# Moving the collection of y two steps later on VectorE in a 9x9 log-polar convolution

## Chip, cores, metric

The kernel runs on one core of a Trainium2 chip. The metric is the device time of one execution in microseconds (us), taken as the median of several runs.

## The reference

x is (32, 256, 28, 28) in fp32. Cut to what matters:

```python
xp = log_pooling(x)        # 12 fixed averages of x over bins of a 9x9 neighbourhood
out = conv(xp, w_conv1)    # 256 -> 256 channels, 4x3 bins each
out = out + conv(x, w_center) + b_center
mean, var = out.mean((0, 2, 3)), out.var((0, 2, 3))
out = (out - mean) * rsqrt(var + 1e-5) * gamma + beta
return relu(out + x)
```

The bins are two rings of six angles each. So each output pixel is a sum over channels of 12 pooled values and the centre, and the batch statistics need all 32 images before any output can be finished.

## The kernel before

The 256 channels are two halves of 128 partitions, c = 0 and c = 1. The work of the first phase is a loop over 32 images and, in each, the two input halves; s = 2 * image + c counts the half images. "Even half" is c = 0 and "odd half" c = 1 below. Every engine runs its own program in a fixed, hand-written order, tied to the others by semaphores that count upwards.

**VectorE** makes, for each half, sums and differences of shifted x (d03, inner, row2, row3, ends, row3v, box4, box3), and from these three pairs of pooled planes (`pooled`, L482 and L490). All matmul data is split in a high part, rounded by ScalarE, and a low part, the rest, taken by VectorE with a subtraction: for `inner` in `inner_split` (L530 and L544), for `pooled` in `pooled_split` (`lo_of_pooled`, L498). `pooled` has two slots, `pooled_split` three (one per pair), `inner_split` one. Two short pieces collect an image's result y from PSUM in `y_stage`: `take_middle(image - 1)` early in the next image's even half, and `take_y(image - 1)` (L460) later in that half, with two additions that need all matmuls of the image (`pooled_done`). Each raises `y_ready`.

**ScalarE** writes the high parts (`split_inner`, L321; `split_pooled`, L331). `split_inner(s)` waits for VectorE's operands (`v_ready`) and until TensorE has left the inner stage of the half before (`inner_done`), since it writes the one `inner_split` over. It also copies a middle result out of PSUM (`copy_m1`) and takes the sums for the statistics (`measure`, which waits for `y_ready`).

**TensorE** has three stages in each half: the middle matmuls (36, L643), which accumulate in banks of their own; the inner stage (24, L655 to L664), which in an even half starts new sums in the banks that take_y reads, and so waits

```python
                        if c == 0:
                            pe.wait_ge(y_ready, CH * image + FREE)
```

that is, until take_y of the image before is through; and the pooled stage (72, L665), three pairs, each waiting for its `pooled_lo_ready` and raising `pooled_done`. Each product is three matmuls (L625 to L627): high by high, high by low weight, low by high weight.

**SP's queue** loads x of the next image, half by half, as soon as VectorE has raised `x_used`, and then stores `y_stage` to DRAM. After the last image the scale and shift of the normalisation are computed, and a second phase reloads y and x, scales, adds, applies relu and stores. Its buffers lie over those of the first phase, and its first loads are released one group after another as TensorE and VectorE finish with them.

The changed function is VectorE's `image_steps`:

Of the kernel before, what the change touches and what calls it, by code (L numbers as in the profile page):

```python
# [7 lines left out]
def conv_bn_relu_program(nc, x, w_raw, b_center, gamma, beta, out, y_dram):  # L8
# [53 lines left out]
    with ctx:  # L62
# [6 lines left out]
        def view(buf, first, *dims):  # L69
            whole = buf[:, :]  # L70
            return bass.AP(whole.tensor, whole.offset + first, [list(whole.ap[0]), *map(list, dims)])
# [137 lines left out]
        def wait_from_one(engine, semaphore, count):  # L209
            if isinstance(count, int) and count <= 0:  # L210
                return
            engine.wait_ge(semaphore, count)
# [188 lines left out]
        def _(dve):  # L401
# [33 lines left out]
            def lo_of_weights(c, groups):  # L435
                for g in groups:
                    a, b, raw, factor = GROUPS[g]
                    dve.wait_ge(w_hi_ready, c * len(GROUPS) + g + 1)
                    if raw is None:
                        source = view(y_stage, 0, (1, (b - a) * CHANNELS))  # L440
                    else:
                        source = view(w_stage, (c * RAW + raw) * CHANNELS, (1, (b - a) * CHANNELS))
                    hi, hi_at = w_part(c, 0, a)
                    lo, lo_at = w_part(c, 1, a)
                    nc.vector.scalar_tensor_tensor(
                        out=view(lo, lo_at, (1, (b - a) * CHANNELS)), in0=source, scalar=factor,
                        in1=view(hi, hi_at, (1, (b - a) * CHANNELS)).bitcast(F32),
                        op0=ALU.mult, op1=ALU.subtract).then_inc(w_lo_ready, 1)

            def take_middle(image):  # L450

                dve.wait_ge(m1_copied, image + 1)
                wait_from_one(dve, y_saved, 16 * image)
                wait_from_one(dve, y_measured, MOMENTS * image)
                m2 = view(acc, (MBANK + CH) * BANK, (BANK, CH), (PITCH, U), (1, H))
                m1 = view(m1_copy, 0, (HALF, CH), (H, U), (1, H))
                add(view(y_stage, 0, (HW, CH), (2 * H, U), (1, H)), m2, m1)
                sub(view(y_stage, H, (HW, CH), (2 * H, U), (1, H)), m1, m2).then_inc(middle_taken, 1)

            def take_y(image):  # L460
                dve.wait_ge(pooled_done, PAIRS * CH * (image + 1))
                dve.wait_ge(middle_taken, image + 1 + FREE)
                for o in range(CH):
                    y = view(y_stage, o * HW, (H, 2), (2 * H, U), (1, H))
                    add(y, view(acc, 2 * o * BANK, (BANK, 2), (H, U), (1, H)), y).then_inc(y_ready, 1)
# [13 lines left out]
            def pooled_slot(c, j):  # L479
                return (PAIRS * c + j) % 2 * PAIR  # L480
# [17 lines left out]
            def lo_of_pooled(s, c, j):  # L498
                dve.wait_ge(pooled_hi_ready, PAIRS * s + j + 1)
                sub(view(pooled_split, (2 * j + 1) * PAIR, (1, PAIR)), view(pooled, pooled_slot(c, j), (1, PAIR)),  # L500
                    view(pooled_split, 2 * j * PAIR, (1, PAIR)).bitcast(F32)).then_inc(pooled_lo_ready, 1)

            def image_steps(image, first=False, second=False):
                for c in range(CH):
                    s = CH * image + c

                    def columns(first_column, step, n, *more):
                        return view(x_pad, c * X_PAD + (first_column + 2) * H, *more, (step * H, n), (1, H))

                    dve.wait_ge(x_loaded[c], 16 * (image + 1))  # L510
                    wait_from_one(dve, inner_lo_ready, 2 * s)
                    sub(view(d03, 1, (U * TALL, 2), (TALL, U), (1, H)),
                        columns(-1, 2, U, (H, 2)), columns(1, 2, U, (H, 2))).then_inc(d_ready, 1)
                    add(view(inner, D1 + 1, (PITCH, U), (1, H)), columns(0, 2, U), columns(1, 2, U))
                    sub(view(inner, D2 + 1, (PITCH, U), (1, H)), columns(1, 2, U), columns(0, 2, U))
                    dve.wait_ge(d_ready, s + 1)
                    add(view(inner, VD, (HALF, 2), (H, U), (1, H)),
                        view(d03, 0, (U * TALL + 1, 2), (TALL, U), (1, H)),
                        view(d03, 1, (U * TALL + 1, 2), (TALL, U), (1, H))).then_inc(v_ready, 1)
                    if first:  # L520
                        lo_of_weights(c, range(INNER_GROUPS))
                    if c == 0 and not first:
                        take_middle(image - 1)

                    wait_from_one(dve, pooled_ready, PAIRS * s)
                    add(view(row2, ROW2_H + 4, (ROW2_H, W + 1), (1, H)), columns(-1, 1, W + 1),
                        columns(0, 1, W + 1)).then_inc(row2_ready, 1)

                    dve.wait_ge(inner_hi_ready, 2 * s + 1)
                    sub(view(inner_split, INNER, (1, SD)), view(inner, 0, (1, SD)),  # L530
                        view(inner_split, 0, (1, SD)).bitcast(F32)).then_inc(inner_lo_ready, 1)

                    dve.wait_ge(row2_ready, s + 1)
                    add(view(row3, 1, (ROW3_H, W + 2), (1, H)), view(row2, 4, (ROW2_H, W + 2), (1, H)),
                        columns(0, 1, W + 2)).then_inc(row3_ready, 1)
                    add(view(ends, 2, (ENDS_H, W), (1, H)), columns(-2, 1, W), columns(2, 1, W))\
                        .then_inc(ends_ready, 1)

                    dve.wait_ge(row3_ready, s + 1)
                    add(view(row3v, 2, (ROW3V_H, W + 2), (1, H + 1)), view(row3, 0, (ROW3_H, W + 2), (1, H + 1)),  # L540
                        view(row3, 1, (ROW3_H, W + 2), (1, H + 1))).then_inc(row3v_ready, 1)

                    dve.wait_ge(inner_hi_ready, 2 * s + 2)
                    sub(view(inner_split, INNER + SD, (HALF, 2), (H, U), (1, H)),  # L544
                        view(d03, 2, (U * TALL - 2, 2), (TALL, U), (1, H)),
                        view(inner_split, SD, (HALF, 2), (H, U), (1, H)).bitcast(F32)).then_inc(inner_lo_ready, 1)

                    if first:
                        lo_of_weights(c, range(FIRST_OUTER_GROUP - 1, len(GROUPS)))
                        if c == 0:  # L550
                            transform_weights(1)

                    dve.wait_ge(ends_ready, s + 1)
                    nc.vector.sem_inc(x_used, 1)
                    dve.wait_ge(row3v_ready, s + 1)
                    add(view(box4, 0, (BOX4_H, W + 2), (1, H + 3)), view(row3v, 0, (ROW3V_H, W + 2), (1, H + 3)),
                        view(row3v, 2, (ROW3V_H, W + 2), (1, H + 3))).then_inc(box4_ready, 1)
                    add(view(box3, 1, (BOX3_H, W + 2), (1, H + 2)), view(row3v, 1, (ROW3V_H, W + 2), (1, H + 2)),
                        view(row3, 1, (ROW3_H, W + 2), (1, H + 2))).then_inc(box3_ready, 1)

                    dve.wait_ge(box4_ready, s + 1)
                    pooled_sums(s, c, 0, box4, 0, 4 * BOX4_H + 3, BOX4_H, row2, 0, 5 * ROW2_H + 8, ROW2_H)
                    dve.wait_ge(box3_ready, s + 1)
                    pooled_sums(s, c, 1, box3, 4, 4 * BOX3_H - 4, BOX3_H, row2, 8, 5 * ROW2_H - 8, ROW2_H)
                    lo_of_pooled(s, c, 0)
                    if c == 0 and not first:
                        take_y(image - 1)
                    short_sum(s, c, 0)
                    short_sum(s, c, 1).then_inc(pooled_ready, 1)
                    lo_of_pooled(s, c, 1)  # L570
                    lo_of_pooled(s, c, 2)
                    if second and c == 0:
                        make_pivot()
# [3 lines left out]
            dve.wait_ge(zeroed, ZEROED)  # L577
            transform_weights(0)
            image_steps(0, first=True)
            image_steps(1, second=True)  # L580
            with dve.Fori(2, IMAGES) as image:
                image_steps(image)
# [135 lines left out]
```

## Time and profile before

| | |
|---|---|
| median of 3 runs | 1658.74 us (1658.73 to 1658.78) |
| profiled execution, its own time | 1658.78 us |
| its span in the profile | 1657.0 us |
| VectorE busy | 1526.6 us, 92% |
| TensorE matmuls busy | 1480.0 us, 89% |
| TensorE weight loads busy | 1477.1 us, 89% |
| ScalarE busy | 640.4 us, 39% |
| mean granted TensorE clock | 0.951 |

Times in the profile count from the start of the span. A busy share is an average over the whole span; the loop over the images ends at about 1505 us, and behind it TensorE has nothing to do. A matmul counts as busy from its start to its modelled end, and the next one starts before that end, so matmul starts and not durations give TensorE's pace. On VectorE too an instruction's start to start is a little less than its duration where the next one follows without a wait.

### The profile page before, as it was taken

Reading aid. Unit: us, or ns where it says so; the run is one execution under the profiler, and the core shown is the slowest. Engines: PE = TensorE matmul, PEld = TensorE weight load, DVE = VectorE, ACT = ScalarE, POOL = GpSimd, SP = SyncE. Lnnn points to the kernel's source line nnn. Section 1 sums busy time; section 2 is a strip of 40 time slices with the busy share of each in tenths; the row PEclk is TensorE's granted clock in tenths of the full one; section 3 lists DMA queues with packets and bytes.
Section 4 is the critical chain, followed back from the end, with each engine's and each line's share of the span. In section 5 each row is a group of like instructions: output and inputs, shape, how many; then the busy total and the mean of one; then the engine's idle time right before and its main releaser. Section 6 shows DMA issues by size and latency. Waiting matters only on the chain.

```text
span 1657.0 us, 21919 instructions
## 1 busy us (share of the span) xinstructions
PE 1480.0 (89%) x8468; PEld 1477.1 (89%) x8468; DVE 1526.6 (92%) x1455; ACT 640.4 (39%) x689; POOL 2.7 (0%) x21
## 2 busy tenths in 40 slices
PE   6899999999999999999999999999999999992000
PEld 6899999999999999999999999999999999992000
DVE  8999999999999999999999999999999999996323
ACT  3234343343343443334333344333443343434423
POOL 0000000000000000000000000000000000000000
PEclk8999999999999999999999999999999999996555
DMA  2011111001111011110111111111001111049999
GB/s 112 20 35 33 39 39 39 18 30 39 39 39 39 29 39 39 39 37 11 39 39 39 39 31 37 39 39 39 14 34 39 39 39 39 29 189 420 425 424 383
DMA packets 28616, 129.54 MB, mean 78 GB/s; under 512 B 3521, under 2 KB 3521, under 8 KB 28609
## 3 DMA queue, kind: packets, MB, share of 16 engines
q1 hardware_dynamic: 23744, 103.77, 17.5%
q10 hardware_dynamic: 4864, 25.69, 3.7%
q8 instruction: 2, 0.03, 0.0%
q14 instruction: 6, 0.04, 0.0%
HBM read 78.88 MB, written 50.58 MB: 78 GB/s over the span
## 4 chain that ended last, share of the span: by engine, by line
PE 83%; DVE 6%; SPq 5%; DMA 3%; issue 1%; ACT 1%; ACTq 0%; DVEq 0%
PE acc L625 28%; PE acc L627 28%; PE acc L626 28%; SPq L266 3%; DMA phase<-x 2%; SPq L263 2%; DVE pooled L402 1%; DMA out<-phase 1%; DVE pooled_split L403 1%; DVE inner_split L403 1%; DVE row L402 1%; ACT phase L394 0%; DVE inner L402 0%; DVE y_stage L402 0%; DMA w_stage<-w_raw 0%
## 5 line engine op out<-in xcount | busy, mean ns | idle before, releaser
L334 ACT ACTIVATE pooled_split<-pooled 128x1456 fp32r<-128x1456 f32 x192 | 273.5, 1425 | 678.4 <-DVE pooled L402 669.0
L403 DVE TENSOR_TENSOR pooled_split<-pooled,pooled_split 128x1456 fp32r<-128x1456 f32 x192 | 315.1, 1668 | 0.3 <-ACT pooled_split L334 0.3
L625 PE MATMUL acc<-pooled_split,w_first 128*128 128x364 f32 x768 | 253.6, 330 | 2.7 <-DVE pooled_split L403 2.7
L625 PE MATMUL acc<-pooled_split,w_outer 128*128 128x364 f32 x768 | 252.3, 329 | 1.0 <-DVE pooled_split L403 1.0
L626 PE MATMUL acc<-pooled_split,w_first 128*128 128x364 f32 x768 | 252.6, 329 | 0.0
L627 PE MATMUL acc<-pooled_split,w_first 128*128 128x364 f32 x768 | 252.4, 329 | 0.0
L626 PE MATMUL acc<-pooled_split,w_outer 128*128 128x364 f32 x768 | 252.2, 328 | 0.0
L627 PE MATMUL acc<-pooled_split,w_outer 128*128 128x364 f32 x768 | 251.9, 328 | 0.0
L625 PE MATMUL acc<-inner_split,w_first 128*128 128x406 f32 (+1 forms) x640 | 222.5, 348 | 17.5 <-DVE inner_split L403 11.1
L627 PE MATMUL acc<-inner_split,w_first 128*128 128x406 f32 (+1 forms) x640 | 222.4, 348 | 0.0
L625 PE MATMUL acc<-inner_split,w_inner 128*128 128x406 f32 (+1 forms) x640 | 221.2, 346 | 1.1 <-DVE inner_split L403 1.1
L626 PE MATMUL acc<-inner_split,w_first 128*128 128x406 f32 (+1 forms) x640 | 221.8, 347 | 0.0
L627 PE MATMUL acc<-inner_split,w_inner 128*128 128x406 f32 (+1 forms) x640 | 221.1, 345 | 0.0
L626 PE MATMUL acc<-inner_split,w_inner 128*128 128x406 f32 (+1 forms) x640 | 220.5, 344 | 0.0
L402 DVE TENSOR_TENSOR pooled<-box,row 128x1456 f32<-128x1456 f32 x128 | 208.2, 1668 | 0.0
L324 ACT ACTIVATE inner_split<-inner 128x1600 fp32r<-128x1600 f32 x64 | 98.8, 1543 | 187.4 <-DVE inner L402 139.3
L625 PEld LDWEIGHTS acc<-pooled_split,w_first 128*128 128x128 f32 x768 | 144.4, 188 | 3.0 <-DVE pooled_split L403 3.0
L625 PEld LDWEIGHTS acc<-pooled_split,w_outer 128*128 128x128 f32 x768 | 144.3, 188 | 1.4 <-DVE pooled_split L403 1.4
L626 PEld LDWEIGHTS acc<-pooled_split,w_first 128*128 128x128 f32 x768 | 144.4, 188 | 0.0
L627 PEld LDWEIGHTS acc<-pooled_split,w_first 128*128 128x128 f32 x768 | 144.4, 188 | 0.0
L627 PEld LDWEIGHTS acc<-pooled_split,w_outer 128*128 128x128 f32 x768 | 144.4, 188 | 0.0
L626 PEld LDWEIGHTS acc<-pooled_split,w_outer 128*128 128x128 f32 x768 | 144.4, 188 | 0.0
(82 smaller groups left out, 2124.2 us busy)
## 6 DMA issues: line engine op xcount, KB each, us to landing
x_pad<-x SPq DMA_DIRECT2D x64, 392.0 KB, 3.4
y_dram<-y_stage SPq DMA_DIRECT2D x31, 784.0 KB, 5.1
phase<-y_dram SPq DMA_DIRECT2D x30, 784.0 KB, 28.5
phase<-x SPq DMA_DIRECT2D x30, 784.0 KB, 30.7
out<-phase ACTq DMA_DIRECT2D x30, 784.0 KB, 15.9
w_stage<-w_raw SPq DMA_DIRECT2D x2, 896.0 KB, 6.8
out<-x_pad ACTq DMA_DIRECT2D x2, 784.0 KB, 20.1
w_stage<-w_raw SPq DMA_DIRECT2D x2, 768.0 KB, 8.3
```

The costliest lines, as they stand in the source:

```text
L263: sp.dma_start(y_slot(d), y_dram[tail_image(round_, d)]).then_inc(tail_loaded[d], 16)
L266: sp.dma_start(x_slot_whole(d), x[tail_image(round_, d)].rearrange("p c w h -> p c (w h)"))\
L324: nc.scalar.activation(view(inner_split, 0, (1, SD)), view(inner, 0, (1, SD)), ACT.Copy)\
L334: nc.scalar.activation(view(pooled_split, 2 * j * PAIR, (1, PAIR)), view(pooled, (PAIRS * c + j) % 2 * PAIR, (1, PAIR)), ACT.Copy)\
L402: add = lambda out_, a, b: nc.vector.tensor_tensor(out_, a, b, ALU.add)
L403: sub = lambda out_, a, b: nc.vector.tensor_tensor(out_, a, b, ALU.subtract)
L625: nc.tensor.matmul(place, hi_w, hi_in, start=start, stop=False)
L626: nc.tensor.matmul(place, lo_w, hi_in, start=False, stop=False)
L627: return nc.tensor.matmul(place, hi_w, lo_in, start=False, stop=stop)
```

## The change

The call of `take_y(image - 1)` and its condition move within VectorE's order of an even half. Before, take_y stands behind `lo_of_pooled(s, c, 0)` and ahead of both short sums. After, it stands behind the short sums and `lo_of_pooled(s, c, 1)`, and ahead of `lo_of_pooled(s, c, 2)`. Odd halves, the first image and the last take_y, behind the loop, stay as they are.

```diff
                     lo_of_pooled(s, c, 0)
-                    if c == 0 and not first:
-                        take_y(image - 1)
                     short_sum(s, c, 0)
                     short_sum(s, c, 1).then_inc(pooled_ready, 1)
                     lo_of_pooled(s, c, 1)
+                    if c == 0 and not first:
+                        take_y(image - 1)
                     lo_of_pooled(s, c, 2)
```

## Rows read from the trace of the kernel before

**Rows 1.** The page, busy time by engine (us, share of span, instructions).

```profile
PE 1480.0 (89%) x8468; PEld 1477.1 (89%) x8468; DVE 1526.6 (92%) x1455; ACT 640.4 (39%) x689; POOL 2.7 (0%) x21
```

**Rows 2.** Image loop: us, PE PEld DVE ACT POOL busy, granted clock, DMA share, GB/s.

```profile
400.00:800.00 400.00, 400.00 (x2299) 399.89 (x2299) 393.44 (x365) 158.15 (x169) 0.00 (x0) 1.00 0.11 35
```

**Rows 3.** Waits over the span: who waited for whom, us in total, times, longest.

```profile
ACT inner_split L324 <- PE acc L627: 48.1, 14, 3.4
...
PE acc L625 <- DVE y_stage L402: 6.4, 2, 5.2
```

**Rows 4.** Timeline of TensorE, images 1 and 2: start, duration, instruction, [idle before].

```profile
83.57 0.70 PE L625 MATMUL acc<-inner_split,w_first 128*128 128x392 f32 x1 [5.22 <-DVE y_stage L402]
...
89.41 0.33 PE L625 MATMUL acc<-pooled_split,w_first 128*128 128x364 f32 x1
...
132.36 0.44 PE L625 MATMUL acc<-inner_split,w_first 128*128 128x392 f32 x1 [1.15 <-DVE y_stage L402]
...
136.75 0.33 PE L625 MATMUL acc<-pooled_split,w_first 128*128 128x364 f32 x1
...
159.76 0.33 PE L625 MATMUL acc<-pooled_split,w_outer 128*128 128x364 f32 x1
```

**Rows 5.** Timeline of TensorE, end of image 30 and image 31.

```profile
1445.52 0.33 PE L625 MATMUL acc<-pooled_split,w_outer 128*128 128x364 f32 x1
...
1464.15 0.34 PE L625 MATMUL acc<-inner_split,w_first 128*128 128x392 f32 x1
...
1491.43 0.33 PE L625 MATMUL acc<-pooled_split,w_outer 128*128 128x364 f32 x1
```

**Rows 6.** Timeline of VectorE, image 2 and image 31.

```profile
130.46 1.84 DVE L402 TENSOR_TENSOR y_stage<-acc,y_stage 128x784 f32<-128x784 f32 x2
...
1447.35 1.82 DVE L403 TENSOR_TENSOR inner_split<-inner,inner_split 128x1600 fp32r<-128x1600 f32 x1
...
1459.58 1.84 DVE L402 TENSOR_TENSOR y_stage<-acc,y_stage 128x784 f32<-128x784 f32 x2
```

**Rows 7.** Timeline of ScalarE, image 15's odd and image 31's even half.

```profile
735.49 1.54 ACT L324 ACTIVATE inner_split<-inner 128x1600 fp32r<-128x1600 f32 x1 [2.37 <-DVE inner L402]
...
1445.77 1.54 ACT L324 ACTIVATE inner_split<-inner 128x1600 fp32r<-128x1600 f32 x1 [3.44 <-PE acc L627]
```

**Rows 8.** Timeline of VectorE, image 15, both halves, and into image 16.

```profile
713.84 1.82 DVE L403 TENSOR_TENSOR inner_split<-inner,inner_split 128x1600 fp32r<-128x1600 f32 x1
...
724.48 1.67 DVE L403 TENSOR_TENSOR pooled_split<-pooled,pooled_split 128x1456 fp32r<-128x1456 f32 x1
726.06 1.85 DVE L402 TENSOR_TENSOR y_stage<-acc,y_stage 128x784 f32<-128x784 f32 x2
727.83 1.73 DVE L402 TENSOR_TENSOR pooled<-box,ends 128x728 f32<-128x728 f32 x2
729.48 3.25 DVE L403 TENSOR_TENSOR pooled_split<-pooled,pooled_split 128x1456 fp32r<-128x1456 f32 x2
...
737.07 1.83 DVE L403 TENSOR_TENSOR inner_split<-inner,inner_split 128x1600 fp32r<-128x1600 f32 x1 [0.69 <-ACT inner_split L324]
...
747.71 1.67 DVE L403 TENSOR_TENSOR pooled_split<-pooled,pooled_split 128x1456 fp32r<-128x1456 f32 x1
749.42 1.75 DVE L402 TENSOR_TENSOR pooled<-box,ends 128x728 f32<-128x728 f32 x2
751.08 3.25 DVE L403 TENSOR_TENSOR pooled_split<-pooled,pooled_split 128x1456 fp32r<-128x1456 f32 x2
...
759.65 1.82 DVE L403 TENSOR_TENSOR inner_split<-inner,inner_split 128x1600 fp32r<-128x1600 f32 x1
```

**Rows 9.** The tile y_stage: ScalarE's statistics, ns min/median/max.

```profile
L350 ACT ACTIVATE m_copy<-y_stage,minus_pivot x128: 929/948/961, 91.5 to 1507.9; 128x784 f32<-128x784 f32 x128
```

**Rows 10.** Stretches behind TensorE's waits of image 1 and image 2, columns as in rows 2.

```profile
83.57:86.70 3.13, 3.13 (x10) 3.13 (x11) 3.13 (x4) 1.42 (x1) 0.00 (x0) 0.50 0.00 0
...
132.40:137.00 4.60, 4.60 (x26) 4.60 (x27) 4.60 (x4) 2.88 (x4) 0.00 (x0) 1.00 0.00 0
```

## The prediction

> **What bounds the kernel now.** I read five views, in this order. The page's busy shares come first [rows 1]: VectorE 92%, TensorE 89%, so VectorE looks like the bound. A stretch of the image loop says otherwise [rows 2]: from 400 to 800 us TensorE is busy for 400.00 us, its weight loads for 399.89, VectorE for 393.44. In the loop TensorE has no gap, and VectorE is close behind. Then the waits over the span [rows 3]: TensorE waits for y_stage twice only, 6.4 us in all, and ScalarE waits 14 times for TensorE before it writes inner_split. These two waits, at the two ends of one loop of dependences, decide the case.
>
> To see how they lie I followed the images through the timelines, engine by engine. I write T for the start of TensorE's inner stage in an even half (c = 0, L655 to L664), the stage that must wait for take_y of the image before. The first two rows of [rows 4] are its two waits: image 1 at 83.57 and image 2 at 132.36. After that T follows TensorE's own work: image 31 has T = 1464.15 [rows 5], so 29 images took 1464.15 - 132.36 = 1331.79 us, 45.92 each. VectorE's take_y runs just ahead of T: in image 31 it ends at 1459.58 + 1.84 = 1461.42 [rows 6], 2.73 us before T. That is the whole spare time at the end of the run; in image 2 it was nothing (take_y ended at 132.30, T = 132.36).
>
> The other end: late in the run VectorE is already held back by TensorE. TensorE leaves the inner stage of image 30's odd half at 1445.52 [rows 5]; ScalarE, which waited 3.44 us for that, writes inner_split from 1445.77 [rows 7], and VectorE takes its low part from 1447.35 [rows 6]. There is one inner_split, so VectorE can't run further ahead.
>
> **The change, part by part.** No instruction is added or dropped; take_y's two additions go behind short_sum twice and lo_of_pooled(1).
>
> *How much later take_y ends.* All from image 15 [rows 8]. Now: lo_of_pooled(0) starts at 724.48, take_y at 726.06 (1.58 later), the short sums at 727.83. After: lo_of_pooled(0), then directly the short sums. That order stands in every odd half already: 747.71 to 749.42 is 1.71 us, 0.13 more than 1.58, since the short sums wait for pooled_lo_ready of the instruction just ahead. Then 749.42 to 751.08 = 1.66 for the sums, and 1.58 for lo_of_pooled(1) before the next may start (the row of two, 3.25, is two of 1.67 less an overlap of 0.09). So take_y starts and ends 1.71 + 1.66 + 1.58 - 1.58 = 3.37 us later. The bounds: 3.24 if the 0.13 doesn't appear, 3.5 if the additions overlap less with their new neighbours.
>
> The Trainium skill (VectorE: DVE Perf Modes, section The DRAIN you can't avoid) says that a semaphore between two Vector instructions costs nothing extra. The odd halves' 0.13 us disagrees. By the rule the delay would be 3.24, and the sum below 29 x 0.13 + 0.13 = 3.9 us lower, some 1681.9.
>
> *What the short sums and lo_of_pooled(1) gain.* They come 1.77 us earlier, and so does ScalarE's split of pair 2. Nobody waits for them: TensorE has no wait on pooled_split in the loop. Worth 0. ScalarE's statistics of the first y half (measure, two passes of 0.95 us [rows 9] and a short read of the sum behind each) start later, when take_y's first addition ends, 0.9 us before its second, and must end before ScalarE's next inner_split, 4.7 us after take_y (worked out below). Worth 0. The copy of y to DRAM is issued from SP's queue behind two loads of x that wait for the odd half, later than take_y in either order. Worth 0 but in the last image, whose copy lies 2.7 us later against TensorE and has over 10 us until the next loads can start.
>
> *The start.* In images 1 and 2 T waits for take_y, so it moves with it: image 2's T goes to 132.36 + 3.37 + 0.13 (the short sums' wait of image 1 is before it too) = 135.86. Image 1's wait of 5.2 grows to 8.6 us. It already ends with the granted clock at 0.50 for 3.1 us [rows 10]; if the clock stays low longer, image 2's wait of 1.15 us hides as much.
>
> *The loop, where the cost is.* After the change take_y is the last thing T waits for, and the way back closes a cycle over one image:
> - from T, just after a wait, to the end of the next odd half's inner stage: 159.76 - 132.36 = 27.40 [rows 4];
> - to ScalarE's inner_split: 1445.77 - 1445.52 = 0.25;
> - to VectorE's low part of it: 1447.35 - 1445.77 = 1.58;
> - from there to take_y's end: 727.91 - 713.84 = 14.07 in image 15 [rows 8], and the same in image 31 [rows 6]; with the delay, 17.44;
> - from its end to T: 132.36 - 132.30 = 0.06.
>
> Sum: 27.40 + 0.25 + 1.58 + 17.44 + 0.06 = 46.73 us, where TensorE alone needs 45.92. Before the change the same sum is 43.36, which is why T doesn't wait there. So TensorE waits about 0.8 us in each image.
>
> Is this cycle the longest? VectorE's own way from take_y's end to the next even low part: the next odd inner_split can start when TensorE leaves the even inner stage, 0.06 + (136.75 - 132.36) + 0.25 = 4.70 after take_y's end; VectorE's operands for it are there 4.34 after (735.49 less the last low part's start at 729.48 + 1.58, less 0.08 of overlap [rows 7, 8]), so TensorE decides by 0.36. Then 1.58, and 759.65 - 737.07 = 22.58 to the next even low part [rows 8]: 28.86. Through TensorE it is 0.06 + 27.40 + 0.25 + 1.58 = 29.29. The second is longer, by 0.43. Two nested cycles, then: 46.73, and 28.86 + 17.44 = 46.30 should the first be shorter than I think. Both are over 45.92.
>
> *Sum.* T of image 31: 135.86 + 29 x 46.73 = 1491.03, against 1464.15: 26.88 later. Behind its wait TensorE needs 27.40 instead of 27.28 (1491.43 - 1464.15 [rows 5]) for the next stretch: 0.12. VectorE's lead over TensorE in the last half is the same to 0.2 us, so the tail, in which output and reloads fill the DMA engines, moves as a whole. The profiled execution took 1658.78 us (1657.0 span), 0.04 over the median: 1658.78 + 27.00 = 1685.8, and 1685.7 beside the median.
>
> **Rivals.**
> 1. *Paid once.* T slips by 3.4 us in the first images, and after that VectorE's lead carries it, as its lead grew by 0.1 us an image in the trace (take_y from 130.46 to 1459.58 [rows 6] is 45.83 an image against T's 45.92): 1658.7 + 3.5 = 1662.2. For it speaks that take_y is off TensorE's path in 29 of 31 images; against it, that a larger lead is just what inner_split doesn't allow. It needs a cycle under 45.92, 0.81 less than mine.
> 2. *The inner cycle alone*, 46.30, if ScalarE gets inner_split 0.43 us sooner in even halves than summed: 3.5 + 29 x 0.38 + 0.1 = 14.6 more, 1673.3.
> 3. *The clock.* Each image's wait of 0.8 us lets TensorE's clock fall to 1.2 GHz (granted 0.50). After image 1's 5.2 us wait it did, and the inner stage took 89.41 - 83.57 = 5.84 us instead of 136.75 - 132.36 = 4.39 in image 2 [rows 4]; 1.45 us in each of 29 images is 42 more: 1728. Against it: after 1.15 us in image 2 it stayed at 1.00 [rows 10]. The Trainium skill (TensorE: Matmul & The Clock Gate, section HAM oscillation) tells of kernels that pay such a fall in every pass of their loop; the trace so far bears out only the fall after the long wait.
> 4. *Not slower.* The spare time hides the move. T has 2.73 us over take_y in image 31; a take_y that ends at most 43.36 + x = 45.92, x = 2.56 us, later costs nothing in the loop, and the first two images' shift of as much gives 1661.3, within 0.2%. For this the two instructions moved past would have to take 2.56, not 3.24 by their rows: their place on the engine would have to hold 0.7 us of slack, and VectorE shows no idle time there.
> 5. *Faster*: if pooled pairs 1 and 2 were late for TensorE, having them 1.77 us earlier would pay up to that in each image. TensorE waits for neither after image 0.
>
> **How the numbers follow.** My cycle 0.80, the inner cycle 0.06, paid once 0.05, not slower by slack 0.03, the clock 0.04, faster 0.02. A measurement of this kernel can tell about 0.2% (3.3 us) from no change. For the likeliest case the unknowns are the 0.13 (3.9 us over all), the 0.12 behind a wait (3.5 us if short waits don't cost it) and about as much upward: 1678 to 1692. Reaching some way to the inner cycle: 1674 to 1692. Paid once lies on the 0.2% line and is split between same and slower: faster 0.02, same 0.05, slower 0.93.
>
> **What the new profile would show.** T waits for y_stage in each of images 1 to 31, 0.7 to 0.9 us in the loop, some 24 us beside image 1's 8.6; images 46.7 apart. take_y starts directly behind lo_of_pooled(1). VectorE waits for ScalarE's inner_split in both halves: about 1.05 us in odd ones (0.69 now [rows 8]) and 0.4 in even ones. The low part of pair 0 starts 1.71 before the short sums in both halves. The clock stays at 1.00 after image 1. I am wrong if images stay 45.9 apart, if TensorE's waits stop after a few images, or if they come with a clock of 0.50.

## The result and the profile after

The changed kernel takes 1685.98 us (median of 4 runs, 1685.67 to 1686.25) against 1658.76 us before: a ratio of 1.0164, 95% interval 1.0146 to 1.0181. It is 27.2 us slower; the forecast was 1685.7. The profiled execution took 1686.6 us, 0.6 over the median. Its first weights came late: VectorE's first `d` starts at 10.15 us in it, 9.16 before, so times of the new trace are about 1.0 us later from the start on.

The page's busy shares hardly move (compare [rows 1]), its chain of work that ended last does:

```profile
PE 1489.2 (88%) x8468; PEld 1476.5 (88%) x8468; DVE 1531.3 (91%) x1455; ACT 645.3 (38%) x689; POOL 2.7 (0%) x21
...
PE 50%; DVE 27%; issue 11%; SPq 5%; ACT 4%; DMA 3%; DVEq 0%; ACTq 0%
```

The chain before:

```profile
PE 83%; DVE 6%; SPq 5%; DMA 3%; issue 1%; ACT 1%; ACTq 0%; DVEq 0%
```

TensorE's share of that chain falls from 83% to 50%, and VectorE and ScalarE together have 31% of it where they had 7%. The stretch of the loop that [rows 2] shows, with the same columns:

```profile
400.00:800.00 400.00, 395.20 (x2261) 392.08 (x2261) 387.21 (x360) 155.15 (x166) 0.00 (x0) 1.00 0.10 33
```

TensorE is no longer busy throughout, and did 2261 matmuls where it did 2299, at the same clock of 1.00. VectorE lost 6 us of busy time there as well: both wait for each other. The waits over the span, for those of [rows 3]:

```profile
ACT inner_split L324 <- PE acc L627: 200.7, 60, 3.4
...
DVE inner_split L403 <- ACT inner_split L324: 42.2, 60, 1.1
...
PE acc L625 <- DVE y_stage L402: 25.0, 31, 8.6
```

Both ends of the cycle wait in nearly every pass: TensorE for y in 31 images (2 before), ScalarE for TensorE in 60 halves (14 before). TensorE's timeline, images 1, 2, then 30 and 31 (for [rows 4] and [rows 5]):

```profile
87.89 0.69 PE L625 MATMUL acc<-inner_split,w_first 128*128 128x392 f32 x1 [8.58 <-DVE y_stage L402]
...
136.81 0.45 PE L625 MATMUL acc<-inner_split,w_first 128*128 128x392 f32 x1 [0.95 <-DVE y_stage L402]
...
1445.06 0.45 PE L625 MATMUL acc<-inner_split,w_first 128*128 128x392 f32 x1 [0.54 <-DVE y_stage L402]
...
1472.45 0.33 PE L625 MATMUL acc<-pooled_split,w_outer 128*128 128x364 f32 x1
...
1491.78 0.44 PE L625 MATMUL acc<-inner_split,w_first 128*128 128x392 f32 x1 [0.53 <-DVE y_stage L402]
```

With T again for the start of TensorE's inner stage in an even half, T of image 2 to T of image 31 is 1491.78 - 136.81 = 1354.97 us, 46.72 an image. Image 31's pass, on ScalarE (for [rows 7]):

```profile
1472.71 1.54 ACT L324 ACTIVATE inner_split<-inner 128x1600 fp32r<-128x1600 f32 x1 [3.43 <-PE acc L627]
```

and on VectorE (for [rows 6] and [rows 8]):

```profile
1474.28 1.82 DVE L403 TENSOR_TENSOR inner_split<-inner,inner_split 128x1600 fp32r<-128x1600 f32 x1 [0.34 <-ACT inner_split L324]
...
1484.93 1.67 DVE L403 TENSOR_TENSOR pooled_split<-pooled,pooled_split 128x1456 fp32r<-128x1456 f32 x1
1486.63 1.74 DVE L402 TENSOR_TENSOR pooled<-box,ends 128x728 f32<-128x728 f32 x2
1488.29 1.67 DVE L403 TENSOR_TENSOR pooled_split<-pooled,pooled_split 128x1456 fp32r<-128x1456 f32 x1
1489.88 1.84 DVE L402 TENSOR_TENSOR y_stage<-acc,y_stage 128x784 f32<-128x784 f32 x2
```

The whole cycle can be read off these rows: T 1445.06, inner stages done 1472.45 (27.39), ScalarE 1472.71 (0.26), VectorE's low part 1474.28 (1.57), take_y's end 1489.88 + 1.84 = 1491.72 (17.44), T 1491.78 (0.06). Sum 46.72.

### The profile page after: what moved, and what is told of

Same layout as the page of the kernel before. It is cut to its first block, busy times and chain, and to the rows that moved or that the text cites. A ratio compares the mean times of both kernels' runs of the same rounds, so it can differ in the third digit from the quotient of the medians.

```text
span 1684.8 us, 21919 instructions
## 1 busy us (share of the span) xinstructions
PE 1489.2 (88%) x8468; PEld 1476.5 (88%) x8468; DVE 1531.3 (91%) x1455; ACT 645.3 (38%) x689; POOL 2.7 (0%) x21
## 4 chain that ended last, share of the span: by engine, by line
PE 50%; DVE 27%; issue 11%; SPq 5%; ACT 4%; DMA 3%; DVEq 0%; ACTq 0%
PE acc L625 17%; PE acc L627 16%; PE acc L626 16%; DVE pooled_split L403 6%; DVE pooled L402 6%; DVE inner_split L403 5%; SPq L266 3%; ACT inner_split L324 3%; DVE box L402 2%; DVE y_stage L402 2%; DVE row L402 2%; DMA phase<-x 2%; SPq L263 2%; DMA out<-phase 1%; ACT phase L394 0%
## 5 line engine op out<-in xcount | busy, mean ns | idle before, releaser
L625 PEld LDWEIGHTS acc<-inner_split,w_first 128*128 128x128 f32 x640 | 121.6, 190 | 47.3 <-DVE y_stage L402 35.4
L403 DVE TENSOR_TENSOR inner_split<-inner,inner_split 128x1600 fp32r<-128x1600 f32 x64 | 116.8, 1824 | 42.2 <-ACT inner_split L324 42.2
L625 PEld LDWEIGHTS acc<-pooled_split,w_first 128*128 128x128 f32 x768 | 144.4, 188 | 2.7 <-DVE pooled_split L403 2.7
L350 ACT ACTIVATE m_copy<-y_stage,minus_pivot 128x784 f32<-128x784 f32 x128 | 121.3, 948 | 64.7 <-DVE y_stage L402 50.1
L625 PEld LDWEIGHTS acc<-pooled_split,w_outer 128*128 128x128 f32 x768 | 144.3, 188 | 1.4 <-DVE pooled_split L403 1.4
L626 PEld LDWEIGHTS acc<-pooled_split,w_first 128*128 128x128 f32 x768 | 144.4, 188 | 0.0
```

The costliest lines, as they stand in the source:

```text
L350: nc.scalar.activation(m1_copy[:, :], view(y_stage, o * HW, (1, HW)), function, bias=minus_pivot[:, o:o + 1], accum_out=sums[:, bass.ds((k ...
L403: sub = lambda out_, a, b: nc.vector.tensor_tensor(out_, a, b, ALU.subtract)
L625: nc.tensor.matmul(place, hi_w, hi_in, start=start, stop=False)
L626: nc.tensor.matmul(place, lo_w, hi_in, start=False, stop=False)
```

## The experiments

Each is a change of one of the two kernels, timed beside the kernel before, whose median in these sessions was 1658.83 to 1659.06 us. In the diffs, lines marked - and + are against the kernel named.

**Is it the cycle? A second inner_split** (against the changed kernel; the waits and the last image's order are adapted, and the tail's first loads wait for TensorE's leave of image 30):

```diff
+            with nc.sbuf_tensor("w_stage", [P, size], F32) as w_stage:
+                pass
+            w_stage_r = phase1.enter_context(nc.sbuf_tensor("w_stage_r", [P, size], F32R))
...
+        def split_of(s_c, plain):
+            return inner_split if plain or s_c == 0 else w_stage_r
...
-                wait_from_one(act, inner_done, s)
+                wait_from_one(act, inner_done, free)     # s - 1 in the loop
```

> The changed kernel with a second inner_split (odd halves of images 1 to 30 use it, in the room of w_stage), so that ScalarE waits for TensorE's inner stage of two halves ago and not of the last. Theory A (a cycle from take_y over TensorE's inner stages and the single inner_split back to take_y, 46.73 us an image): the cycle is gone, images fall back to VectorE's own pace, 45.82 + 0.13 = 45.95 us, and only the shift of the start stays: 1658.8 + 3.5 + 0.9 + at most 0.8 for the last image, which goes back to one buffer: 1663 to 1664.5. Rival B (VectorE's own order became the bound, its instructions in the new order simply take 46.7 us an image): no change, 1685 to 1687, images 46.7 apart.

Measured: 1664.94 us (5 runs, 1664.44 to 1665.31), ratio 1.0037 (1.0022 to 1.0051). T in images 29 and 30:

```profile
1376.75 0.35 PE L640 MATMUL acc<-inner_split,w_first 128*128 128x392 f32 x1
...
1422.70 0.35 PE L640 MATMUL acc<-inner_split,w_first 128*128 128x392 f32 x1
```

45.95 an image, the number expected, and no wait shown ahead of T in images 3 to 30 (0.69 us in image 31, which goes back to one buffer). The order on VectorE is the changed kernel's, yet 21 of the 27 us are gone: rival B falls, VectorE's own order costs 45.95 and not 46.7. The total is 0.4 us over the range given.

**Is there a threshold? take_y at three places** (against the changed kernel):

```diff
                     short_sum(s, c, 1).then_inc(pooled_ready, 1)
+                    [behind_sums: take_y here]
                     lo_of_pooled(s, c, 1)
-                    [take_y of the changed kernel]
                     lo_of_pooled(s, c, 2)
+                    [behind_lo2: take_y here]
```

> take_y between the short sums and lo_of_pooled(1), so 1.79 us later than in the kernel before (1.71 + 1.66 - 1.58) in place of 3.37. Theory A: the cycle is 43.36 + 1.79 = 45.15 us, under TensorE's 45.92, so nothing in the loop; the start shifts by 1.8 to 1.9: 1660.6, within 1660 to 1661.5. Rival C (the cost grows with the delay from the first microsecond, 27.2 us for 3.37): 1658.8 + 14.5 = 1673.

Measured: 1661.83 us (10 runs, 1661.61 to 1662.79), ratio 1.0018 (1.0009 to 1.0028), 0.3 over the range and 11 under rival C. T goes from 134.27 in image 2 to

```profile
1466.61 0.36 PE L625 MATMUL acc<-inner_split,w_first 128*128 128x392 f32 x1
```

in image 31, 45.94 an image: VectorE's own pace, some 0.13 more than before, had just passed TensorE's 45.92. T stands 0.14 us behind take_y's end in images 3 to 31, too close for a wait to show. I had left those 0.6 us out.

> take_y behind lo_of_pooled(2), 4.95 us later than in the kernel before. Theory A: the cycle is 43.36 + 4.95 = 48.31 us an image, 2.39 over TensorE's own: 1658.8 + 5.1 + 29 x 2.39 + 0.1 = 1733, within 1729 to 1737, and the granted clock stays at 1.00 behind waits of 2.4 us. Rival C (in proportion to the delay): 1658.8 + 40 = 1699. Rival D (waits of this length let the clock fall in each image): 1.4 us more in each, 1774.

Measured: 1748.69 us (4 runs, 1747.87 to 1749.35), ratio 1.0542 (1.0525 to 1.0560): 12 us over the range. Images 15, 16, 29 and 30:

```profile
773.88 0.45 PE L625 MATMUL acc<-inner_split,w_first 128*128 128x392 f32 x1 [2.13 <-DVE y_stage L402]
...
822.20 0.45 PE L625 MATMUL acc<-inner_split,w_first 128*128 128x392 f32 x1 [2.13 <-DVE y_stage L402]
...
1454.98 0.45 PE L625 MATMUL acc<-inner_split,w_first 128*128 128x392 f32 x1 [2.13 <-DVE y_stage L402]
...
1504.87 0.45 PE L625 MATMUL acc<-inner_split,w_first 128*128 128x392 f32 x1 [2.13 <-DVE y_stage L402]
```

The first two are 48.32 us apart, the cycle as summed. The last two are 49.89 apart. The stretches behind the first and the third (columns as in [rows 2]):

```profile
773.90:778.00 4.10, 4.10 (x23) 4.10 (x24) 3.56 (x5) 1.25 (x4) 0.00 (x0) 1.00 0.00 0
1455.00:1460.90 5.90, 5.90 (x24) 5.90 (x25) 3.56 (x5) 1.25 (x4) 0.00 (x0) 0.71 0.00 0
```

Behind the same wait of 2.13 us the granted clock stayed at 1.00 once and averaged 0.71 the other time, where the 24 matmuls took 1.55 us more. That happened in 8 of the 29 images 2 to 30 (first in image 4, last in image 29), 12.4 us in all; a longer cold stretch in image 1, and first weights 0.4 us late, put T of image 2 at 139.56, 2.1 later than the rows gave. So rival D, which I had put at all images or none, holds in part. Rival C falls: from 1.79 to 3.37 to 4.95 us of delay the cost goes 3.0, 27.2, 89.9.

**Which wait carries it? TensorE's wait by output half** (against the changed kernel; FREE is 2 so that the count stays positive):

```diff
-                            pe.wait_ge(y_ready, CH * image + FREE)
+                            pe.wait_ge(y_ready, CH * image + FREE - CH + o + 1)
```

> The changed kernel with TensorE's wait for y_stage split: the inner stage's first output half (12 matmuls, 2.2 us) waits for take_y's first addition only, the second half for the second. Theory A: T comes 0.88 us earlier in the cycle, 46.73 - 0.88 = 45.85 us, under VectorE's own 45.95 and TensorE's 45.92, so the loop's cost is gone and the start's shift is 2.6 instead of 3.5: 1658.8 + 2.6 + 0.9 = 1662.3, within 1661.3 to 1663.3. Rival E (the price is in VectorE's order or in ScalarE's waits, not in TensorE's wait for y): no change, 1686.

Measured: 1661.81 us (10 runs, 1661.73 to 1663.31), ratio 1.0017 (1.0008 to 1.0027). T of images 2 and 31:

```profile
134.95 0.44 PE L625 MATMUL acc<-inner_split,w_first 128*128 128x392 f32 x1
...
1467.09 0.34 PE L625 MATMUL acc<-inner_split,w_first 128*128 128x392 f32 x1
```

That is 45.94 an image. Removing 0.88 us from the cycle gives back 24.2 of 27.2 us. Rival E falls.

**The 0.13 us** (against the changed kernel, even halves alone):

```diff
                     lo_of_pooled(s, c, 0)
+                    lo_of_pooled(s, c, 1)
                     short_sum(s, c, 0)
                     short_sum(s, c, 1).then_inc(pooled_ready, 1)
-                    lo_of_pooled(s, c, 1)
                     take_y ...
```

> The changed kernel, but in even halves lo_of_pooled(1) stands ahead of the short sums, so that an instruction lies between lo_of_pooled(0) and the short sums that wait for it; take_y still stands behind both. Theory A with the row of 0.13 us for that wait: the delay is 3.24, the cycle 46.60, and the total 3.9 us under the changed kernel's 1686.0: 1682.1. By the rule that a semaphore between two Vector instructions costs nothing extra: no change, 1686.0.

Measured: 1682.15 us (4 runs, 1681.88 to 1682.31), 3.8 under the changed kernel. On VectorE in image 30:

```profile
1433.98 3.25 DVE L403 TENSOR_TENSOR pooled_split<-pooled,pooled_split 128x1456 fp32r<-128x1456 f32 x2
1437.15 1.74 DVE L402 TENSOR_TENSOR pooled<-box,ends 128x728 f32<-128x728 f32 x2
1438.81 1.85 DVE L402 TENSOR_TENSOR y_stage<-acc,y_stage 128x784 f32<-128x784 f32 x2
```

From 1433.98 to 1438.81 it is 4.83, where the changed kernel has 1489.88 - 1484.93 = 4.95.

**The other direction, for a faster kernel** (against the kernel before: take_y ahead of `add(view(box4, ...` or, in ahead_of_pooled, ahead of the first pooled_sums):

```diff
+                    if c == 0 and not first:
+                        take_y(image - 1)
                     dve.wait_ge(row3v_ready, s + 1)
                     add(view(box4, ...
...
                     lo_of_pooled(s, c, 0)
-                    if c == 0 and not first:
-                        take_y(image - 1)
```

> take_y moved the other way, ahead of box4 and box3, 6.8 us earlier than in the kernel before. Theory A: images 1 and 2 no longer wait 5.2 and 1.15 us for y; TensorE is then held by VectorE's inner_split of image 1's odd half (3.9 us of room there in the kernel before, less 0.2), and in image 2 it gains the 1.15 as well: T of image 2 some 4.9 us earlier; in the loop the short sums directly behind lo_of_pooled(0) make VectorE's own pace 45.95 against TensorE's 45.92, up to 0.9 us back. 1658.8 - 4.9 + 0.6 = 1654.5, within 1653.5 to 1656. Rival F (take_y so early waits for the last matmuls of the image before, and VectorE loses that time in each image): 1659 or more, images over 46 us.

> take_y ahead of the pooled sums, behind the boxes, 4.8 us earlier than in the kernel before. Theory A: in image 1 T follows take_y at 78.8 instead of TensorE's own 78.2, which the wait for the odd half's inner_split hides; so the same as with take_y ahead of the boxes, 1654.5, within 1653.5 to 1656. Rival F gives less of a wait here than ahead of the boxes, so a time below it.

Measured: 1660.16 us (11 runs, 1659.95 to 1660.93), ratio 1.0008 (0.9998 to 1.0017), and 1660.22 us (11 runs), ratio 1.0008 (0.9999 to 1.0017). Both expectations missed by 4 us and more. The matmuls did end sooner, at 1500.1 instead of 1503.5 us, and the loop's images were 45.92 apart, with no wait of take_y for the matmuls, so rival F is not it either. The time was lost behind the loop. SP's queue can't issue a group of the tail's loads before VectorE's last low part, and VectorE, 0.13 us an image slower, raised it at 1491.1 instead of 1487.9:

```profile
1477.00:1487.50 10.50, 10.50 (x60) 10.49 (x58) 10.47 (x10) 2.85 (x2) 0.00 (x0) 1.00 0.89 350
1487.50:1491.20 3.70, 3.70 (x24) 3.70 (x24) 3.70 (x4) 2.13 (x2) 0.00 (x0) 1.00 0.22 92
```

This is ahead_of_boxes around 1490 us (DMA share and GB/s are the last two columns): a hole of 3.7 us in transfers, where the kernel before had a share of 1.02:

```profile
1487.90:1491.20 3.30, 3.30 (x20) 3.30 (x19) 1.85 (x2) 0.27 (x1) 0.00 (x0) 1.00 1.02 426
```

> take_y ahead of the boxes, and in all halves lo_of_pooled(1) ahead of the short sums, so that these never stand directly behind the instruction they wait for. The kernel with take_y ahead of the boxes alone ended its matmuls 3.4 us sooner and took 1.1 us longer: VectorE, at its own 45.93 us an image, ended its last low part at 1491.1 in place of 1487.9, and with it came the release of the tail's next loads (1491.20 for 1487.89). Theory A with that tail: VectorE's pace is 45.82 - 0.13 = 45.69, so it runs ahead again until the single inner_split stops it, 15.7 us ahead of TensorE's end as in the kernel before, TensorE ends at 1500, and the tail moves as a whole: 1659.0 - 3.5 = 1655.5, within 1654.5 to 1656.5. Rival G (the tail's time hangs on something else than VectorE's last low part): 1660 as with take_y ahead of the boxes alone.

> The kernel before with only lo_of_pooled(1) put ahead of the short sums in all halves, take_y where it was. VectorE is 0.13 us an image faster, which only brings it to the single inner_split's stop sooner; TensorE's waits in images 1 and 2 stay. Theory A: no change, 1659.0, within 0.5. If VectorE's pace were what sets the end, 3 to 4 us less.

The diff leaves take_y out: in lo1_all_ahead it stands ahead of the boxes, in lo1_all_before between `lo_of_pooled(s, c, 0)` and `lo_of_pooled(s, c, 1)`.

```diff
                     lo_of_pooled(s, c, 0)
+                    lo_of_pooled(s, c, 1)
                     short_sum(s, c, 0)
                     short_sum(s, c, 1).then_inc(pooled_ready, 1)
-                    lo_of_pooled(s, c, 1)
                     lo_of_pooled(s, c, 2)
```

Measured: 1753.03 us and 1753.49 us (5 runs each), ratios 1.0567 and 1.0569. Both expectations are off by 94 us and more, for a reason that the trace shows at once. VectorE, lo1_all_before:

```profile
700.34 1.74 DVE L402 TENSOR_TENSOR pooled<-box,ends 128x728 f32<-128x728 f32 x2
703.57 1.67 DVE L403 TENSOR_TENSOR pooled_split<-pooled,pooled_split 128x1456 fp32r<-128x1456 f32 x1 [1.49 <-ACT pooled_split L334]
```

lo_of_pooled(1) has stood between the short sums and lo_of_pooled(2), and its 1.6 us covered ScalarE's split of pair 2 between them. Moved ahead, it left VectorE idle for 1.49 us in every half: 65 waits, 95.7 us. In lo1_first take_y had stood there in its stead, in even halves, and the odd halves were unchanged. These two kernels tell nothing of the tail.

They do bear on rival D. In lo1_all_before T waits for y too, in images 29 and 30:

```profile
1457.25 0.45 PE L625 MATMUL acc<-inner_split,w_first 128*128 128x392 f32 x1 [2.64 <-DVE y_stage L402]
...
1463.19 0.33 PE L625 MATMUL acc<-pooled_split,w_first 128*128 128x364 f32 x1
...
1506.09 0.44 PE L625 MATMUL acc<-inner_split,w_first 128*128 128x392 f32 x1 [1.09 <-DVE y_stage L402]
...
1510.47 0.33 PE L625 MATMUL acc<-pooled_split,w_first 128*128 128x364 f32 x1
```

In image 29 the granted clock averaged 0.71 from 1457.3 to 1463.1, and the stage took 5.94 us in place of 4.38. That happened in 11 of the 18 images with a wait of 2.64 to 2.66 us, and it cost nothing: all images stayed 48.82 to 48.85 apart, VectorE's pace, and TensorE's next wait was shorter by what it had lost.

> The kernel before with take_y's first addition ahead of the boxes, its second where take_y stood (so it still separates lo_of_pooled(0) from the short sums), and TensorE's wait for y split by output half as in wait_by_half. Theory A: VectorE's pace and its end stay; the second addition ends when it did, but TensorE has the first 12 matmuls (2.2 us) of image 1's and image 2's inner stage done by then, so everything from image 2 on comes 2.2 us sooner; loop 45.92 us an image. The tail's first loads come with TensorE's end, and VectorE's last low part at 1487.4 is still in time: 1659.0 - 2.2 = 1656.8, within 1655.5 to 1658. Rival G2 (the tail hangs on VectorE's last low part alone): 1658.6.

```diff
+                    if c == 0 and not first:
+                        take_y(image - 1, (0,))
                     dve.wait_ge(row3v_ready, s + 1)
...
                     lo_of_pooled(s, c, 0)
                     if c == 0 and not first:
-                        take_y(image - 1)
+                        take_y(image - 1, (1,))
...
-                            pe.wait_ge(y_ready, CH * image + FREE)
+                            pe.wait_ge(y_ready, CH * image + FREE - CH + o + 1)
```

Measured: 1667.46 us (5 runs, 1667.34 to 1668.93), ratio 1.0054 (1.0040 to 1.0067), slower by 8.5 where 2.2 faster was expected. Image 29 on VectorE:

```profile
1371.06 0.97 DVE L402 TENSOR_TENSOR y_stage<-acc,y_stage 128x784 f32<-128x784 f32 x1 [0.30 <-PE acc L629]
...
1378.74 0.97 DVE L402 TENSOR_TENSOR y_stage<-acc,y_stage 128x784 f32<-128x784 f32 x1
```

The two additions now span 8.65 us. The first can't start before TensorE leaves the image before, the second must be through before TensorE's second 12 matmuls. With 0.13 us ahead of the additions and 0.06 behind them that is 8.84 us; in ahead_of_boxes, without these waits, TensorE takes 8.67 from its last matmul's end to the same place. So the two ends just overlap, and images are 46.20 apart (T at 1377.46 and 1423.66 in images 29 and 30). A cycle again, and I had checked only one end of it.

**The tail's order** (against ahead_of_boxes):

```diff
-            sp.wait_ge(pooled_lo_ready, PAIRS * CH * IMAGES)
-            load_places(AFTER_FIRST, AFTER_SUMS)
             sp.wait_ge(inner_done, CH * IMAGES)
-            load_places(AFTER_SUMS, AFTER_INNER)
+            load_places(AFTER_SUMS + 1, AFTER_INNER)
+            sp.wait_ge(pooled_lo_ready, PAIRS * CH * IMAGES)
+            load_places(AFTER_FIRST, AFTER_SUMS + 1)
```

> take_y ahead of the boxes as in ahead_of_boxes, and on SP's queue five of the tail's loads (places 17 to 21, over inner_split and w_inner), which need only TensorE's last inner stage (1488.0 there), put ahead of those that need VectorE's last low part (1491.1 there). In ahead_of_boxes the DMA engines were 22% busy from 1487.5 to 1491.2. If that gap is what took back the 3.4 us that the matmuls ended sooner: 1660.2 - 3.1 = 1657, within 1656.3 to 1658. Rival G3 (the tail hangs on the matmuls' end and what follows from it, and the gap doesn't matter): 1660.2, or 1655.6 if something else was lost.

Measured: 1657.07 us (11 runs, 1656.66 to 1657.81) against 1659.02, ratio 0.9988 (0.9979 to 0.9997). The same stretches:

```profile
1487.50:1491.20 3.70, 3.70 (x24) 3.70 (x23) 3.70 (x3) 2.14 (x2) 0.00 (x0) 1.00 0.73 253
1491.20:1497.00 5.80, 5.80 (x37) 5.80 (x36) 1.85 (x3) 0.00 (x0) 0.00 (x0) 1.00 1.02 426
```

The hole is mostly filled, and 3.1 us are back. Of the 4.5 us that ahead_of_boxes lost behind the loop some 1.5 stay unexplained. This is the fastest version of the study, 1.9 us (0.12%) under the kernel before. How it would do without take_y's move was not tried; in the kernel before, VectorE's last low part comes before TensorE's last inner stage, so the swap has nothing to fill there.

## Why the prediction was right, and where its steps were off

*The delay of take_y.* Forecast 3.37. After: lo_of_pooled(0) to take_y is 4.95, less 1.58, so 3.37, with 1.70 for the step that holds the 0.13. Held. The Trainium skill (VectorE: DVE Perf Modes, The DRAIN you can't avoid) says, from a chain of eight tensor_copy, that a semaphore between Vector instructions costs nothing extra. This case disagrees: lo1_first, in which another instruction stands in between, was 3.8 us faster, and the 29 images by 0.13 give that number. Here the measurement decides.

*The cycle.* Forecast 46.73, measured 46.72, every term within 0.01. Its link over inner_split was cut and its link over y shortened, one at a time (two_inner_splits, wait_by_half), and the cost in the loop went both times. That VectorE's own way is shorter by 0.43 shows in the wait of 0.34 us ahead of its low part in even halves.

*The start.* T of image 2 was to be 135.86; less the late first weights it is 135.8. Image 1's wait is 8.58 for 8.6.

*The rivals.* "Paid once" is what the threshold gives below 2.56 us: behind_sums cost 3.0 us, the changed kernel 27.2. The clock's fall did not come with the waits of the changed kernel in the loop (granted clock 1.00 throughout from image 2 on); it came in 8 of 29 images behind waits of 2.13 us in behind_lo2, and in 11 of 18 at waits of 2.65 us in lo1_all_before. The Trainium skill (TensorE: Matmul & The Clock Gate, HAM oscillation) describes this fall in every pass of a loop that waits for DMA; here it came in some passes, at equal waits for VectorE.

*What was off.* The signs I named in the new profile: T's wait was to read 0.7 to 0.9 us, some 24 us over the loop. The trace shows 0.53, and 25.0 - 8.6 = 16.4 us. The time lost is 46.72 - 45.92 = 0.80 us an image all the same. A matmul's shown end lies behind the next one's start (0.34 us long, 0.18 apart), so idle time counted from it misses 0.16 us of each stall; and 0.12 of the 0.80 lies behind T, in the stage that takes 4.39 instead of 4.28 us. The period between starts gives the cost, the idle column does not. VectorE's waits, 1.1 and 0.34 us, were as named (1.05 and 0.4).

## What to carry to other kernels

When two engines run in lockstep through single buffers, don't ask only whether a moved instruction has slack: follow the dependences from it once round to itself, sum one pass, and compare with the bounding engine's period. Below the period a delay is paid once, above it in every pass; here 1.79 us cost 3 us and 3.37 us cost 27. Before moving an instruction, ask also what its own time covers: the cheapest-looking edit of the study, one instruction moved ahead, uncovered a wait of 1.5 us in each half and cost 94 us.

## What the hardware showed that I had not expected

TensorE's clock behind equal idle times of 2.13 us fell in 8 of 29 passes and stayed in the others, and each fall made the stage 1.55 us longer. At idle times of 2.64 to 2.66 us it fell in 11 of 18 passes, in lo1_all_before, where VectorE set the pace and the fall cost nothing. Behind idle times of 0.41 to 1.15 us it did not fall, in the kernel before, the changed one, lo1_first and lo1_all_before. And the short sums' wait for the subtraction directly ahead of them costs 0.12 to 0.13 us, which another subtraction in between takes away.
